# Attention heads in pairs: query tiles taken long and short by turns, and the low parts of the queries and keys made by another engine

### Which function is being tuned?

```python
x = x + attn(layernorm(x))         # x: 4 x 1024 x 128, float32
x = x + ffn(layernorm(x))
# attn, 16 heads of 64, for every batch and head:
s = (q * 64 ** -0.5) @ k.T                    # 1024 x 1024
gm = max(s, axis=-1)                          # over the whole row
p = where(causal_mask, 0, exp(s - gm))
out = (p @ v) / (sum(p, axis=-1) + 1e-8)      # then @ Wo + bo
# ffn: 8 routed experts of width 64 (4 of them chosen from 2 of 4 groups) and a shared one
```

### What was edited?

The eight query tiles of a pair come in the order 0, 7, 6, 1, 2, 5, 4, 3. TensorE's transposes of a block, always of two blocks before, take both heads together, and those of a tile of number 4 or more are cut into two bursts: the smaller behind the first head's scores, the larger behind the second's. The products with the values are made for groups of two successive tiles (0 and 7, 1 and 6, 2 and 5, 3 and 4), half a group in each block, ahead of the unit. ScalarE takes the filled queries and keys into a wide float32 tile, from which GpSimd makes the high and the low part; ScalarE also copies the finished heads. On VectorE the denominators are summed behind the first head's maximum, and inverted behind its mask, in front of the second maximum. The probability tiles fall from 8 to 6. One transposed tile set has 3 buffers in place of 2 x 2.

```diff
@@ -20,17 +20,19 @@
 
 STEPS = 16
 BLOCKS = STEPS // 2
-P_SLOTS = 8
-LAG_T = 4
+P_SLOTS = 6
 LAG_DOWN = 2
 
 
-UNITS = {0: ("q", 0), 1: ("q", 1), 2: ("k", 0), 3: ("k", 1),
-         4: ("project", 1), 5: ("v", 0), 6: ("v", 1), 7: ("project", 0)}
-
-VALUES = {0: ((1, 2, 0, 4),), 1: ((1, 2, 4, 6), (1, 3, 0, 1)), 2: ((1, 3, 1, 5),), 3: ((1, 3, 5, 8),),
-          4: ((0, 0, 0, 3),), 5: ((0, 1, 0, 2),), 6: ((0, 1, 2, 4),), 7: ()}
-VALUES_FIRST = {**VALUES, 4: (), 5: ((0, 0, 0, 3), (0, 1, 0, 2))}
+ORDER = (0, 7, 6, 1, 2, 5, 4, 3)
+GROUPS = [tuple(sorted(ORDER[2 * g:2 * g + 2])) for g in range(4)]
+
+PLACES = [(0, 3), (1, 2), (0, 3), (1, 2)]
+
+UNITS = (("q", 0), ("q", 1), ("project", 0), ("k", 0), ("k", 1), ("project", 1), ("v", 0), ("v", 1))
+
+LATER_X = {0: ((1, 0, False),), 1: ((1, 1, False),), 2: ((2, 0, False), (2, 1, True)), 3: ((3, 0, False),),
+           5: ((3, 1, True),)}
...
+        probsT = [sb(f"probsT{i}", [P, TB + 1, 2, P]) for i in range(3)]
+        wide = [sb(f"wide{i}", [P, HALF]) for i in range(2)]
...
+        ffn_in = [xT[:, (6 + i) * HALF:(7 + i) * HALF].rearrange("p (t d) -> p t d", d=D) for i in range(2)]
+        ffn_T = [b[:].rearrange("p j h q -> p (j h q)")[:, 0:GT * P] for b in probsT[0:2]]
...
+        def tile_of(block):
+            return ORDER[block % BLOCKS]
+
+        def bursts(block):
+
+            t = tile_of(block)
+            return [(0, t + 1)] if t < 4 else [(0, t - 3), (t - 3, t + 1)]
+
+        def bursts_before(block):
+            return block // BLOCKS * 12 + sum(len(bursts(k)) for k in range(block % BLOCKS))
 
         def new_batch(n):
 
             return (n + 2) // HP if n % HP == HP - 2 and n + 2 < PAIRS else None
 
-        def blocks_of(two):
-
-            second = tile_cols(two % 2 * 2 + 1)
-            if two == 0:
-                return [(0, tile_cols(0), tile_cols(0), True, True),
-                        (0, second, tile_cols(1), True, False), (1, second, tile_cols(1), False, True)]
-            both = slice(two % 2 * 2 * P, (two % 2 + 1) * 2 * P)
-            blocks = [(j, both, slice(0, 2 * P), j == 0, j == 2 * two) for j in range(2 * two + 1)]
-            blocks.insert(1, (2 * two + 1, second, tile_cols(1), False, False))
-            return blocks
+        def products(g):
+
+            short, long = GROUPS[g]
+            rest = [(j, 1, False, False) for j in range(short + 1, long + 1)]
+            if short == 0:
+                return [(0, 0, True, True), (0, 1, True, False)] + rest[:-1] + [(long, 1, False, True)]
+            return [(0, None, True, False)] + rest + [(j, None, False, j == short) for j in range(1, short + 1)]
+
+        def middle(g):
+
+            columns = [2 if tile is None else 1 for _, tile, _, _ in products(g)]
+            return min(k for k in range(len(columns)) if 2 * sum(columns[:k]) >= sum(columns))
...
+            def scale(block, h):
+                s = 2 * block + h
+                t, pr = tile_of(block), probs[s % P_SLOTS]
+                pool.wait_ge(rden_ready, block + 1)
+                nc.gpsimd.tensor_scalar(pr[:, 0:(t + 1) * P], pr[:, 0:(t + 1) * P],
+                                        rden[:, s % STEPS:s % STEPS + 1], 1.0,
                                         ALU.mult, ALU.mult).then_inc(scaled, 1)
 
+            def split(m, what, c):
+                i = PARTS.index((what, c))
+                high, rest = (q_high, q_low) if what == "q" else (k_high, k_low)
+                pool.wait_ge(wide_ready, (m - 1) * 4 + i + 1)
+                nc.gpsimd.tensor_scalar(high[m % 2][:, half(c)], wide[i % 2][:], 1.0, 1.0,
+                                        ALU.mult, ALU.mult).then_inc(high_ready, 1)
+                pool.wait_ge(high_ready, m * 4 + i + 1)
+                nc.gpsimd.tensor_tensor(rest[m % 2][:, half(c)], wide[i % 2][:],
+                                        high[m % 2][:, half(c)].bitcast(F32), ALU.subtract).then_inc(low_ready, 1)
+
             for n in range(PAIRS):
-                for s in range(STEPS):
-                    scale(n, s)
-                    if n == 0 and s in (4, 8, 10):
-                        add_bo(1 + (4, 8, 10).index(s))
-                    if new_batch(n) and s in (9, 11):
-                        x_low_part(new_batch(n), (9, 11).index(s))
+                for e in range(BLOCKS):
+                    for h in range(2):
+                        scale(n * BLOCKS + e, h)
+                    if UNITS[e][0] in "qk" and n + 1 < PAIRS:
+                        split(n + 1, *UNITS[e])
+                    if n == 0 and e in (2, 4, 6):
+                        add_bo(e // 2)
+                    if new_batch(n) and e in (5, 6):
+                        x_low_part(new_batch(n), e - 5)
...
+            def take_T(block, k):
+
+                group = block // 2
+                j0, j1 = bursts(block)[k]
+                short = GROUPS[group % 4][0]
+                row = 0 if tile_of(block) == short else short + 1
+                at_least(sc, pv_done, group - 2)
+                sc.wait_ge(t_ready, bursts_before(block) + k + 1)
                 nc.scalar.copy(
-                    buf[:, 0:t + 1, tile_cols(t % 2)].rearrange("p j (r q) -> p r j q", r=2),
-                    turned[:, :, 0:(t + 1) * DH].rearrange("p r (j q) -> p r j q", q=DH)).then_inc(t_taken, 1)
+                    probsT[group % 3][:, row + j0:row + j1, :, :].rearrange("p j h (r q) -> p r (j h) q", r=2),
+                    turned[:, :, 0:2 * (j1 - j0) * DH].rearrange("p r (k q) -> p r k q", q=DH)).then_inc(t_taken, 1)
+
+            def take_wide(m, what, c):
+                i = PARTS.index((what, c))
+                sc.wait_ge(filled, m * 4 + i + 1)
+                at_least(sc, low_ready, m * 4 + i - 1)
+                nc.scalar.activation(wide[i % 2][:], m_ps[:], ACT.Copy,
+                                     scale=QSCALE if what == "q" else 1.0).then_inc(wide_ready, 1)
...
+            def take_heads(n, c):
+                sc.wait_ge(pv_done, n * 4 + 2 * (c + 1))
+                at_least(sc, projected, (n - 1) * 2 + c + 1)
+                nc.scalar.copy(heads[:, half(c)], o_ps[:]).then_inc(o_taken, 1)
...
+                    block = n * BLOCKS + e
+                    if block > 0:
+                        exps(block - 1, 1)
+                        take_unit(*divmod(block - 1, BLOCKS))
+                    if block >= 2 and len(bursts(block - 2)) > 1:
+                        take_T(block - 2, 0)
+                    exps(block, 0)
+                    if block >= 2:
+                        take_T(block - 2, len(bursts(block - 2)) - 1)
...
+                twos = slice(b * 4, b * 4 + 4, 3) if c == 0 else slice(b * 4 + 1, b * 4 + 3)
+                dst = stream[:].rearrange("p (u t) d -> p u t d", t=2)[:, twos, :, :]
+                nc.vector.tensor_tensor(dst, m_ps[:].rearrange("p (u t d) -> p u t d", u=2, t=2), dst,
                                         ALU.add).then_inc(added, 1)
...
-            def finish_unit(n, e):
-                what, c = UNITS[e]
-                if what in "qk" and n + 1 < PAIRS:
-                    low(n + 1, what, c, m_ps[:])
-                if (what, c) == ("project", 1) and n > 0:
-                    add(n - 1, 1)
-                if (what, c) == ("project", 0):
-                    add(n, 0)
-
             for n in range(PAIRS):
                 for e in range(BLOCKS):
-                    if e == 4 and n > 0:
-                        take_heads(n - 1, 1)
-                    if e == 7:
-                        take_heads(n, 0)
-                    if n == 0 and e <= 4:
-                        normalise(1 + e // 2, e % 2)
-                    if n == 0 and e == 4:
-                        normalise(3, 1)
+                    block = n * BLOCKS + e
+                    if e > 0 and UNITS[e - 1][0] == "project" and n > 0:
+                        add(n - 1, UNITS[e - 1][1])
+                    if n == 0:
+                        for b, c, _ in LATER_X.get(e, ()):
+                            normalise(b, c)
                     if n == PAIRS - 1 and e < 6:
                         statistics(range(4 * e, 4 * e + 4))
-                    before_this = n * BLOCKS + e - 1
-                    if before_this >= 0:
-                        denominators(*divmod(before_this, TB))
-                    row_max(n, 2 * e)
-                    if before_this >= 0:
-                        invert(*divmod(before_this, TB))
-                    mask(n, 2 * e)
-                    row_max(n, 2 * e + 1)
-                    mask(n, 2 * e + 1)
-                    finish_unit(n, e)
+                    row_max(block, 0)
+                    if block > 0:
+                        denominators(block - 1)
+                    mask(block, 0)
+                    if block > 0:
+                        invert(block - 1)
+                    row_max(block, 1)
+                    mask(block, 1)
...
+            def transposes(block, k):
```

(203 more changed lines are left out.)

61 lines of the change are left out of this document (16 added, 45 removed).

### What does the profiler show before the change?

The page is one execution under the profiler, slowest core; times in us unless marked ns, Lnnn a source line. Parts: engine busy times, 40 slices in busy tenths (PEclk is TensorE's granted clock), DMA queues, the critical chain, the costliest instruction groups (busy, mean ns, idle before and its releaser), DMA issues.

```text
span 1354.9 us, 32723 instructions
## 1 busy us (share of the span) xinstructions
PE 1282.8 (95%) x12636; PEld 912.2 (67%) x12636; DVE 1100.6 (81%) x2265; ACT 867.2 (64%) x1907; POOL 443.5 (33%) x576
## 2 busy tenths in 40 slices
PE   4899999999999999999999999999999999969898
PEld 2566666666666666666666666666666666648787
DVE  5888888878888888888888888788888888968886
ACT  3666666776676767766666666767676676634443
POOL 3423232333333333333333333333333332322322
PEclk8999999999999999999999999999999999989999
DMA  6122222212111122222222222121112222000000
GB/s 183 48 48 48 48 48 48 48 40 48 40 33 34 46 48 48 48 48 48 49 48 48 48 48 48 40 48 36 32 38 48 48 48 64 2 1 8 17 15 24
DMA packets 34325, 59.65 MB, mean 44 GB/s; under 512 B 7104, under 2 KB 17408, under 8 KB 34176
## 3 DMA queue, kind: packets, MB, share of 16 engines
q1 hardware_dynamic: 29952, 55.50, 17.1%
q10 hardware_dynamic: 4224, 2.10, 0.5%
HBM read 5.15 MB, written 2.10 MB: 5 GB/s over the span
## 4 chain that ended last, share of the span: by engine, by line
PE 64%; DVE 23%; ACT 6%; issue 5%; POOL 1%; DMA 1%; SPq 0%; ACTq 0%; DVEq 0%; POOLq 0%
PE s_ps L901 22%; PE o_ps L927 15%; DVE neg_max L643 12%; PE turned L912 10%; PE m_ps L876 5%; ACT probs L460 4%; PE m_ps L868 3%; DVE s_ps L649 3%; PE m_ps L870 2%; PE m_ps L869 2%; PE turned L1067 2%; DVE k_low L618 1%; DVE heads L662 1%; ACT probsT L470 1%; PE turned L1057 1%
## 5 line engine op out<-in xcount | busy, mean ns | idle before, releaser
L643 DVE TENSOR_REDUCE neg_max<-s_ps 128x1 f32<-128x1024 f32 x512 | 623.9, 1219 | 74.0 <-PE s_ps L901 73.9
L380 POOL TENSOR_SCALAR probs<-probs,rden 128x640 f32<-128x640 f32 (+7 forms) x512 | 375.2, 745 | 766.6 <-DVE rden L658 766.6
L470 ACT COPY probsT<-turned 128x640 f32<-128x640 f32 (+7 forms) x512 | 327.1, 639 | 285.7 <-PE turned L912 281.8
L460 ACT ACTIVATE probs<-s_ps,neg_max 128x640 f32<-128x640 f32 (+7 forms) x512 | 381.3, 746 | 83.0 <-DVE s_ps L649 82.2
L927 PE MATMUL o_ps<-probsT,v 128*64 128x256 f32 (+1 forms) x2688 | 299.8, 359 | 2.0 <-ACT probsT L470 1.9
L912 PEld LDWEIGHTS turned<-ident,probs 64*128 64x128 f32 x4608 | 196.5, 138 | 129.7 <-issue 72.8
L901 PE MATMUL s_ps<-k_high,q_high 64*128 64x512 f32 x512 | 236.9, 463 | 16.9 <-ACT probs L460 9.8
L912 PE MATMUL turned<-ident,probs 64*128 64x64 f32 x4608 | 242.2, 228 | 9.1 <-POOL probs L380 3.5
L901 PE MATMUL s_ps<-k_high_swap,q_high_swap 64*128 64x512 f32 x512 | 237.7, 464 | 10.9 <-ACT probs L460 9.3
L927 PEld LDWEIGHTS o_ps<-probsT,v 128*64 128x64 f32 x2688 | 165.3, 137 | 105.4 <-issue 45.3
L901 PE MATMUL s_ps<-k_low,q_high 64*128 64x512 f32 x512 | 201.6, 394 | 0.0
(11 more groups left out here) (135 smaller groups left out, 1577.5 us busy)
## 6 DMA issues: line engine op xcount, KB each, us to landing
q_high_swap<-q_high SPq DMA_DIRECT2D x64, 256.0 KB, 3.5
q_low_swap<-q_low SPq DMA_DIRECT2D x64, 256.0 KB, 4.7
k_high_swap<-k_high SPq DMA_DIRECT2D x64, 128.0 KB, 2.9
k_low_swap<-k_low SPq DMA_DIRECT2D x64, 128.0 KB, 3.0
stream<-in_L_attn_x SPq DMA_DIRECT2D x4, 512.0 KB, 5.9
out<-wqk ACTq DMA_DIRECT2D x8, 256.0 KB, 2.3
wo<-in_L_attn_Wo SPq DMA_DIRECT2D x1, 512.0 KB, 6.8
wqk<-in_L_attn_Wq SPq DMA_DIRECT2D x1, 448.0 KB, 6.5
```

Source lines behind the costliest of these rows:

```text
L380: nc.gpsimd.tensor_scalar(pr[:, 0:(t + 1) * P], pr[:, 0:(t + 1) * P], rden[:, s:s + 1], 1.0, ALU.mult, ALU.mult).then_inc(scaled, 1)
L460: nc.scalar.activation(probs[s % P_SLOTS][:, 0:(t + 1) * P], s_ps[s % 2][:, 0:(t + 1) * P], ACT.Exp, bias=neg_max[:, s:s + 1], accum_out=e ...
L470: nc.scalar.copy(buf[:, 0:t + 1, tile_cols(t % 2)].rearrange("p j (r q) -> p r j q", r=2), turned[:, :, 0:(t + 1) * DH].rearrange("p r (j ...
L643: nc.vector.tensor_reduce(neg_max[:, s:s + 1], s_ps[s % 2][:], AX.X, ALU.max, negate=True)\
```

### How fast was the old version?

| what | value |
|---|---|
| time, median of 3 runs | 1356.72 us (1356.4 to 1359.88) |
| the profiled execution: its time, and the span of its profile | 1356.77 us, 1354.9 us |
| TensorE (PE) busy | 1282.8 us, 95% of the span |
| VectorE (DVE) busy | 1100.6 us, 81% |
| ScalarE (ACT) busy | 867.2 us, 64% |
| GpSimd (POOL) busy | 443.5 us, 33% |
| chain that ended last | PE 64%, DVE 23%, ACT 6%, issue 5% |
| granted TensorE clock | 0.988 of full speed, mean |

### Did it help?

New time over old: 1.0432, so slower.

The changed kernel takes 1417.07 us (median of 4 runs, 1416.33 to 1417.69) against 1358.3 us before: the ratio is 1.0432, with a 95% interval of 1.0412 to 1.0453. The prediction was 1334 us; the time rose by 59 us.

What follows compares the result with a forecast made beforehand. TensorE was taken to bound the attention: 34.4 us of work plus about 1.6 to 2 us of waits in a pair's 36.0. Saving 0.7 us x 32, or 22 us, from 1358.3 gave 1334 us, range 1308 to 1354.

Steps and rivals of the forecast that it cites:

- The kernel is bound by TensorE with about 2 us of waits in a pair of heads, and VectorE's low parts are not in the way: Attention: 34.4 us of TensorE work in a pair's 36.0, 1.6 to 2 us waits; VectorE doesn't end most waits.
- TensorE's work stays the same: Attention on TensorE: the change removes no work; the same transposes and the same columns of products remain.
- Waits of 0.7 us behind tile 7 and 0.5 behind tile 5 remain: Blocks behind tiles 7 and 5: the transposed tile is short, so waits of about 0.7 and 0.5 us stay.
- 0.2 us more for the single transpose tile: TensorE's transposes: having a single transpose tile leaves a further wait of 0.2 us in a pair.
- A burst between the scores shortens the wait for the exp: Between a block's two scores: a burst lengthens TensorE's 4.4 to 5.3 us beside a 5.5 us chain, for long transposed tiles.
- Some 0.7 us of waits go: TensorE's waits in a pair of heads: some 0.7 us are saved, times 32 is 22 us.
- The way to the other side is GpSimd: First bursts: late GpSimd scaling and splits stop TensorE 0.4 us more in four long blocks, about 1385 us; slower: 0.12.

### Why was the prediction wrong?

The prediction was 22 us faster, the measurement is 59 us slower (1417.07 us against 1358.3). The main cause is a new wait of TensorE for ScalarE's copies, 1.3 us in a pair of heads, 42 us over 32 pairs. The transposes of both heads go into the one PSUM tile that there is, and those of a long tile in two bursts, the first of 16, 12, 8 or 4 and the second of 16. The second burst follows the first behind a single head's scores, which take 0.8 us. But a copy of 16 transposes lasts 1.01 us, starts 0.1 us after the burst, and the next burst starts 0.14 us after it. Before, the two bursts of a block had both heads' scores, 1.5 us, between them. The second cause is that two blocks have nothing but one head's scores to cover the wait for the exp, and one of these exps stands behind a copy as well: the second scores' wait for the exp rose from 0.7 to 1.6 us a pair.

With the copies of the transposes cut to half (0.58 us) and every order kept, the kernel took 1372.68 us: 44 of the 59 us are gone. Some 30 of them come from the bursts that wait for a copy and 13 from the exp behind a copy. With only the products with the values moved to where TensorE waits for the exp, it took 1379.72 us, 37 less.

Step by step:

- *The kernel is bound by TensorE with about 2 us of waits in a pair of heads, and VectorE's low parts are not in the way.* The path was right: VectorE lost 115 us of work and its maxima got 202 us more idle time in front of them over a stretch of 890 us; nothing was gained by it. The 2 us were too many. They were read from the idle time of TensorE's weight load (33.7 us in 600), which also counts time in which TensorE was still multiplying: one wait of the kernel after reads 1.39 us there and 0.96 us at the multiplication. By the starts of TensorE's pieces the second scores waited 0.7 us for the exp, and other waits came to 0.7.
- *TensorE's work stays the same.* Nearly so: the products with the values went from 8.8 to 9.0 us a pair, and scores behind a burst take 0.80 us in place of 0.69 to 0.78. That is a few tenths of a us of the 1.8 that a pair lost.
- *Waits of 0.7 us behind tile 7 and 0.5 behind tile 5 remain.* The first is mis-sized: the second scores started 1.92 and 1.28 us into these blocks where 0.8 is free of waits, so 1.1 and 0.5 us. The step had left out that the second exp of tile 7 stands in ScalarE's queue behind the copy of tile 3's sixteen transposes. With that copy moved behind the exp the kernel took 1407.35 us, 10 less. That moving the products there gave 37 us shows that this wait is real time, and that work which could cover it stood behind it.
- *0.2 us more for the single transpose tile.* This is the term that failed most. The second bursts started 0.65, 0.44 and 0.22 us after the scores in front of them had ended, in the blocks of tiles 1, 2 and 3: 1.3 us a pair, 42 us in all.
- *A burst between the scores shortens the wait for the exp.* It was put where it can't: the bursts lie in the blocks of tiles 1, 2, 3 and 0, and the exp that the second scores need there is done at most 0.43 us into the block, before the first scores of 0.8 us are. With the first burst moved behind both scores the kernel was faster, 1398.67 us.
- *Some 0.7 us of waits go.* As much did go: the transposes with the waits behind them fell from 6.0 to 5.3 us a pair. But the second scores' wait for the exp, where the prediction had looked for most of it, rose by 0.9 us and the wait for the copies came on top. The scores, with the waits behind them, rose from 13.1 to 15.5. Over 32 pairs the balance is the 54 us by which the attention got longer from its first exp to its last; the other 5 lie behind the last exp and weren't taken apart.
- *The way to the other side is GpSimd.* It was ScalarE. No wait of TensorE for GpSimd stands among those from 400 to 1000 us.

The gains are not terms that add. Moving the burst and moving the products together gave 1406.84 us, more than either alone, because a burst that comes later makes its copy later, and ScalarE takes exps and copies in the order of the program. So the shares of the two causes overlap (44 and 37 us of 59). Taking the tiles in rising order with the rest of the change kept gave 1433.45 us: it is not the turns of long and short tiles that cost the time. What was not tried is a way that takes nothing away and keeps the copy of each first burst near 0.37 us, the longest that one head's scores hid, and the scaling and splits of GpSimd put back alone. The last 14 us of the kernel with half the copies weren't taken apart either; in it the second scores still started 0.7 and 0.5 us late behind tiles 7 and 5.

### What carries over to other kernels?

When two pieces of work share one PSUM tile, compare the drain of the first with the work between them on the producer, piece by piece: the sum of busy time over an engine (ScalarE stood at 64% before and after) says nothing about it. For the longest tile each drain kept its length here (1014 ns before, 1006 after, for 16 transposes), but the work between its two bursts fell from 1.5 to 0.8 us. Count the way there and back too: 0.8 us of scores hid a copy of 0.37 us, not one of 0.8. Work meant to cover a wait has to stand in the block where the wait is: write down, for each block, when the awaited result is done and what TensorE has to do until then, with the fixed order of the second engine's queue in the same table.

### What did the runs show of the hardware?

- ScalarE's copy out of PSUM took 1006 ns for 1024 columns, 794 for 768, 581 for 512 and 368 for 256: about 0.83 ns a column and a fixed 155 ns, in this case's rows. The Trainium skill, page "ScalarE: Activation LUTs", section "What ACT_TABLE_LOAD costs", states 186 ns and 0.833 ns a column for an activation with immediate scale and bias; this gives an estimate of 1039 ns for 1024 columns, and the trace agrees within 4%. A burst of twice the width is thus nearly twice as long to drain.
- Behind ScalarE's idle time of 1.61 us for a burst stood an exp of 0.48 us that began only when the copy had run, 1.3 us after its scores were masked. The Trainium skill, page "PSUM — Partial Sum Buffer", section "Engine vs sequencer instructions", says that ScalarE's queue is strictly first in, first out; the trace agrees.
- In the kernel after, score products that followed transposes, fills or projections took 0.80 us to the next piece, and those that followed scores without a wait 0.70. I had counted no such cost for a burst between two scores; here it is 0.1 us in each of four blocks.
- ScalarE's copy started 0.10 us after the end of the burst that it waited for, and the burst that waited for the copy started 0.14 us after the copy's end (medians from 400 to 1000 us).
- GpSimd's subtraction of 128 x 512 elements took 1286 ns and its copy 622, where VectorE had made the low part in one instruction of 692 ns.
